# Three bias tiles of local attention and its network: 64 rows or 128 rows

**Profile.** One profiled execution on the slowest core, in us unless ns is written; L12 is line 12 of the kernel. 1 busy time (PEld: TensorE's weight loads), 2 busy tenths in 40 slices (PEclk: granted clock), 3 DMA queues, 4 the chain that ended last, 5 costly groups with the idle time before them and its releaser, 6 DMA issues. The chain is left out here.

```text
span 3453.3 us, 96795 instructions
## 1 busy us (share of the span) xinstructions
PE 2938.2 (85%) x35815; PEld 2159.3 (63%) x35815; DVE 2361.2 (68%) x6126; ACT 1551.4 (45%) x3112; POOL 1310.6 (38%) x1616
## 2 busy tenths in 40 slices
PE   2999999997997999988887887788829999988887
PEld 1666666665774777778855665556616666655554
DVE  3587698793555888867867676667636777666666
ACT  1475576673442333320043332323306677666665
POOL 0476576673331111100025555556550000155555
PEclk9597698796997999989998777867859999999999
DMA  3011111101221000000011111111123434322222
GB/s 114 22 40 38 38 41 39 39 29 36 71 73 43 19 24 18 18 2 4 3 30 42 45 43 35 41 39 43 43 64 84 97 95 97 85 76 79 75 78 70
DMA packets 282520, 170.58 MB, mean 49 GB/s; under 512 B 94716, under 2 KB 269192, under 8 KB 281864
## 3 DMA queue, kind: packets, MB, share of 16 engines
q1 hardware_dynamic: 265736, 131.53, 13.7%
q0 software_dynamic: 16384, 33.59, 3.2%
HBM read 75.13 MB, written 71.30 MB: 42 GB/s over the span
## 5 line engine op out<-in xcount | busy, mean ns | idle before, releaser
L2303 DVE TENSOR_TENSOR e_glo<-e_g,e_ghi 128x512 f16<-128x512 f32 x540 | 373.7, 692 | 251.2 <-ACT e_ghi L2210 190.8
L2205 ACT ACTIVATE e_g<-psum,b 128x512 f32<-128x512 f32 x540 | 370.2, 688 | 291.4 <-PE psum L2359 233.2
L2189 POOL DMA_INDIRECT e_got<-ys_dram,e_idx x256 | 251.9, 984 | 615.3 <-DMA ys_dram<-e_yo 423.8
L2376 PE MATMUL psum<-w2hi,e_ghi 128*128 (+1 forms) x2160 | 401.1, 221 | 72.6 <-DVE e_glo L2303 59.7
L2378 PE MATMUL psum<-w2lo,e_ghi 128*128 (+1 forms) x2160 | 395.8, 221 | 2.9 <-issue 2.9
L2380 PE MATMUL psum<-w2hi,e_glo 128*128 (+1 forms) x2160 | 396.0, 221 | 2.3 <-issue 2.3
L2376 PEld LDWEIGHTS psum<-w2hi,e_ghi 128*128 128x128 f16 x2160 | 212.8, 99 | 207.4 <-DVE e_glo L2303 89.9
L1738 POOL DMA_INDIRECT xs_dram<-m_xt,m_idxl x256 | 269.2, 1052 | 110.5 <-issue 72.5
L485 POOL TENSOR_TENSOR pT<-pT,rpbx 128x512 f32<-128x512 f32 x128 | 162.7, 1271 | 225.2 <-ACT pT L533 225.2
L2378 PEld LDWEIGHTS psum<-w2lo,e_ghi 128*128 128x128 f16 x2160 | 213.2, 99 | 36.8 <-issue 6.1
L2210 ACT ACTIVATE e_ghi<-psum,b 128x512 f16<-128x512 f32 x334 | 228.1, 683 | 0.0
(11 more groups left out here) (329 smaller groups left out, 7663.7 us busy)
## 6 DMA issues: line engine op xcount, KB each, us to landing
ys_dram<-e_yo SPq DMA_DIRECT2D x71, 256.0 KB
xT<-in_xT SPq DMA_DIRECT2D x16, 512.0 KB, 3.8
xw<-in_x SPq DMA_DIRECT2D x16, 512.0 KB, 4.7
f_xm<-x_dram SPq DMA_DIRECT2D x32, 256.0 KB, 2.8
mid_dram<-f_xm SPq DMA_DIRECT2D x32, 256.0 KB
l_t<-mid_dram SPq DMA_DIRECT2D x16, 512.0 KB
m_t<-mid_dram SPq DMA_DIRECT2D x16, 512.0 KB
res_dram<-m_rest SPq DMA_DIRECT2D x16, 512.0 KB
```

The lines of the kernel that those rows point to most:

```text
L2189: gp.indirect_dma_start(out=got[:, q % 2, k, t, :], out_offset=None, in_=ys, in_offset=bass.IndirectOffsetOnAxis(idx[:, q // 2, i:i + 1], 0))\
L2205: ac.activation(g32[:, c % 4, :], bank(c % 4), ACT.Gelu, bias=bias, scale=1.0 / WSCALE)\
L2303: ve.tensor_tensor(glo[:, c % 4, :], g32[:, c % 4, :], ghi[:, c % 4, :], ALU.subtract)\
L2376: pe.matmul(o, ghi[:, c % 4, g], w2hi[:, e, f, :], start=first and t == 0, stop=False, skip_group_check=True)
```

**Timings so far.**

| | us |
|---|---|
| median of three timed runs | 3271.81 |
| lowest and highest | 3254.0, 3293.57 |
| span of the profiled execution | 3453.3 |
| PE, DVE, ACT, POOL busy in it | 2938.2, 2361.2, 1551.4, 1310.6 |

**Computes.**

```
qkv = win @ qkv_w.T + concat([q_bias, zeros, v_bias])    # windows of 64 tokens, 16 heads of 8
attn = softmax(l2n(q) @ l2n(k).T * scale + rpb + mask)
out = (attn @ v) @ proj_w.T + proj_b
x = x + ln(out) * g1 + b1
h = gelu(x @ fc1_w.T + fc1_b)
x = x + ln(h @ fc2_w.T + fc2_b) * g2 + b2
```

**Patch.** The three tiles get 128 rows instead of 64, and the bias products use all 128 rows of the tile of ones. The added rows are zero, so the sums are the same. Nothing else is changed: the order of instructions on every engine is the one before, and no wait is added or removed.

```diff
-                qb2 = keep("qb2", [64, 2 * C], F16)
-                pb2 = keep("pb2", [64, C], F16)
-                fb2 = keep("fb2", [64, C], F16)
+                qb2 = keep("qb2", [P, 2 * C], F16)
+                pb2 = keep("pb2", [P, C], F16)
+                fb2 = keep("fb2", [P, C], F16)
...
-                            pe.matmul(bank(6)[:, P:2 * P], ones16[0:64, :], pb2[:], start=False, stop=True)\
+                            pe.matmul(bank(6)[:, P:2 * P], ones16[:], pb2[:], start=False, stop=True)\
                                 .then_inc(pj_ps.sem, 1)
...
-                                i = pe.matmul(o, ones16[0:64, :], qb2[:], start=False, stop=True)
+                                i = pe.matmul(o, ones16[:], qb2[:], start=False, stop=True)
...
-                                    pe.matmul(bank(4 + q.r), ones16[0:64, :], fb2[:].unsqueeze(1).to_broadcast([64, 4, C]),
+                                    pe.matmul(bank(4 + q.r), ones16[:], fb2[:].unsqueeze(1).to_broadcast([P, 4, C]),
                                               start=True, stop=False, skip_group_check=True)
```

**Forecast.** PE was taken to bound most stages, level with VectorE in the attention at the higher clock. Savings of 9.4 + 19.9 + 12.7 + 1.6 = 44 us, off the 3272 us median, gave 3228 us; range 3185 to 3280 us.

**Outcome.** The kernel now needs 1.5% less time.

The changed kernel takes 3206.31 us (median of four runs, 3190.8 to 3213.2), against 3281.18 us (four runs, 3254.0 to 3293.6) for the kernel before, timed beside it. The ratio is 0.9853, with an interval of 0.9805 to 0.9901. With more runs on another chip it was 0.9824 (0.978 to 0.9868), 3198.3 us against 3259.6. The ratios here compare only the faster runs of each kernel, while the medians of all runs are 75 and 61 us apart. By the ratios the change makes the kernel 1.5 to 1.8% faster, 48 to 57 us. The forecast of 3228 us was a gain of 44 us on a median of 3272, and its range was 3185 to 3280 us.

The account below looks back on a forecast made before the run.

Parts of the forecast that it names:

- The drain: Around 64-row bias products: PE's array runs empty when the rows in use change; 0.30 us saved per network group.
- Rival (a): At the bias products: nothing is hidden, the gaps stay and the time stays at 3272 us; chance 0.12.
- The term at the higher clock: Attention at 2.4 GHz: 0.29 us saved in each of 43.8 pairs of beats, 12.7 us.
- VectorE's floor: Attention at the higher clock: a pair of beats cannot fall much under 9.70 us, though PE could do 9.09.
- the rest of its idle time is its own chain: Attention, higher clock: beyond 0.29 us a pair waiting for PE, VectorE's idle time stays despite a faster PE.
- The sum: Whole kernel: network 9.4, lower clock 19.9, higher clock 12.7, first and last beats 1.6, together 44 us saved.
- rival (d): Granted clock falls less or recovers earlier: 34 us more gained by half, 67 us by all; chance 0.15.
- a sign for it: Attention's mean clock moving from 0.82 by over a few hundredths means the clock rivals decide the time, not the gaps.
- Rival (c): Granted clock falls more often: 105 us more at the lower clock loses the 44 us gained; chance 0.12.

Follow-up runs that it names:

- net_only: Kernel before with only the network's bias tile (L984) on 128 rows: 3270.3 us against 3304.0, ratio 0.9836.
- rows96: Changed kernel with 96 rows instead of 128 in all three bias tiles: 3205.5 us, ratio 0.9865 (0.964 to 1.0091) to before.
- before_more_cols: Kernel before with each attention bias product given twice, the second of zeros on 64 rows: 3313.7 us, ratio 1.014.
- less_dve_before: Kernel before with half of VectorE's multiplication by the position bias (L608) left out: 3282.9 us, ratio 1.0046.
- after_again: The changed kernel once more, against before on one chip with more rounds: 3198.3 us against 3259.6, ratio 0.9824.
- qk_only: Kernel before with only the query and key bias tile (L753) on 128 rows: 3225.8 us, ratio 0.975.
- proj_only: Kernel before with only the output projection's bias tile (L717) on 128 rows: 3225.7 us, ratio 0.9735.
- att_only: Kernel before with only the attention's two bias tiles (L753, L717) on 128 rows: 3209.1 us, ratio 0.9696.
- att_no_bias: Kernel before with the attention's two bias products (L753, L717) left out: 3293.5 us, ratio 1.0138.

**Why the prediction was right.**

**The drain** is as the sum had it. A turn of L752 and L753 is 0.54 us (worked out: 0.55), the first chunk of the network 1.32 us (1.32), a pair at the lower clock 13.79 us (13.76), the network 9.4 us less in `net_only` (9.4) and 8.5 in the changed kernel. Rival (a), that nothing is hidden, fell with every run; `rows96` and `before_more_cols` show what the gap hangs on.

**The term at the higher clock** was too small, and for a reason the prediction had wrong. It held PE and VectorE to be level before, took one pair of 9.99 us as typical, and set VectorE's floor to 9.70 us from the time it had waited for PE. The runs show PE, with the exponentials that it waits for, as the bound before (9.83 us with and without half of L608), and 9.42 as the pair in which PE waits for VectorE. The gain of a pair is 0.41 us, not 0.29. The step that was wrong is "the rest of its idle time is its own chain": part of that idle time went when PE came earlier, though no rule in the rows would have told how much. Right was that PE would then wait for the normalised outputs (L595). Without that wait a pair is at 9.15 us or under; no run shows how far. With 0.41 the term is 43.8 x 0.41 = 18 us instead of 12.7.

**The sum** at the granted clock of the profile of before is then 9.4 + 19.9 + 18 + 1.6 = 49 us, and 48 to 57 was measured by the ratios, 61 and 75 us by the medians.

**The clock**, rival (d), came true in part beside the forecast. The prediction had named a sign for it: if the attention's mean clock moved from 0.82 by more than a few hundredths, (c) or (d) would decide the time and not the gaps. In the profiles it moved to 0.91, so by its own sign the forecast is right only in part, and that the time came so near 3228 us is in part luck: the sum had too little for the gaps at the higher clock and nothing for the granted clock. But for the last visit, the visits at the lower clock are of 13.7 us or less in all seven kernels profiled that have 128 or 96 rows in at least one bias product of the attention. In the profiles of the four with 64 they last 23.9 to 160.4 us, the longest in `less_dve_before`, ten full pairs. From the first maxima to the last the attention fell from 712.9 to 634.1 us, 79 us, and the pairs' own savings make up about 40; the time at the lower clock in it fell from 257 to 117 us.

How much of the gain in the timed runs is the clock's stays open. Beside `after_again`, seven runs of before have a clock of 0.906 to 0.912 over the whole program and take 3251 us on average; five runs of the changed kernel at 0.908 to 0.915 take 3196. These 54 us at nearly one clock are close to the 49 of the gaps, and speak for them as the main part there. But `qk_only`, `proj_only` and `att_only` were 78 to 95 us under the median of before on their chip, two to five times what their gaps explain. There before was at 0.89 on average over the whole program and these three at 0.91, which fits (d) and does not measure it.

**Rival (c)**, the clock falling more often with the kernel slower for it, did not happen: there are more visits than before, nine against four ahead of the last, but short ones. (The prediction read three falls from the row of clocks; the trace has these four and the last.) `att_no_bias` bears out its mechanism: PE waits for VectorE, the clock falls, and a kernel with less work loses 1.4%. The prediction saw the wait and not what would cause it, the collision of L629 with L485. That this collision is the whole cause is not shown, since no run takes it away and leaves the rest.

**What to carry to other kernels.**

A small product on 64 rows between products on 128 costs twice: a weight load waits before it and another after it, 0.3 us here for a product of 0.1 to 0.2 us, and padding the operand with zero rows cost nothing that these runs show. Look for idle time "issue" before a weight load whose rows differ from its neighbours'. Where PE is made faster in a loop in which VectorE and GpSimd are over 75% busy, look at which of them starts first where they meet, since in `att_no_bias` a start 0.1 us too late went with a loss in place of a gain.

**What was not expected of the hardware.**

- 96 rows behave as 128 (a turn of 0.55 us), 64 do not (0.84 us).
- Two loads of 64 rows follow each other within 0.02 us; the gap stands where 64 and 128 rows meet, and is not the small operand's own.
- VectorE's 128x512 f32 product took 0.69 us alone and 1.70 us where a GpSimd product of the same size had started 0.11 us earlier; that product took 1.27 us where it came first and 1.62 us where it came second.
- With both bias products of the attention on 64 rows, the profiled executions stayed at the lower clock for 23.9 to 160.4 us at a time, in pairs in which PE, before, was busy for 14.60 of 14.96 us. With one or both on 96 or 128 rows all visits but the last were of 13.7 us or less. In `att_no_bias` it fell about forty times, mostly within 4.6 us of the start of a stretched L629.
